# Layer 2 of the first tile of half 1 turned, its layer 3 on VectorE with a store of its own

### What is the reference?

```python
s = jnp.sum(e, axis=-1)                      # e: 512 x 39 x 64
z = s[:, ROW] * s[:, COL]                    # 512 x 741
h = jnp.concatenate([z, dense_ctx], axis=1)  # 512 x 757
h = jnp.maximum(h @ W_top1 + b_top1, 0.0)    # 512 x 512
h = jnp.maximum(h @ W_top2 + b_top2, 0.0)    # 512 x 256
y = h @ W_top3                               # 512 x 1
```

### What was edited?

Layer 2 of tile 0 of half 1 has its operands exchanged, so that its rows lie on the partitions. VectorE adds the bias and does relu and layer 3 for it, and the 128 results have a store of their own. The relu on ScalarE, the relu on VectorE and the layer 3 on TensorE for that tile are gone. For the last tile each 128 units of layer 2 are written to a bank of their own (`pair_ps` bank 0, `h1_ps` bank 3), and y to bank 2 of `h1_ps`; the copy and the last store handle 128 numbers.

```diff
-        h2 = sb("h2", [P, HIDDEN2 // P, HALF], fp32)
+        h2 = sb("h2", [P, HIDDEN2 // P, P], fp32)
-        biased = sb("biased", [P, 2, HIDDEN2], fp32)
-        weighted = sb("weighted", [P, 2, HIDDEN2], fp32)
-        y_tiles = sb("y_tiles", [P, 2], fp32)
+        biased = sb("biased", [P, 3, HIDDEN2], fp32)
+        weighted = sb("weighted", [P, 3, HIDDEN2], fp32)
+        y_tiles = sb("y_tiles", [P, 3], fp32)
...
-        def h2_ps(h, m):
-            return look_ps[:, m * HALF:(m + 1) * HALF] if h == 0 else turn_ps[:, 0:HALF] if m == 0 else pair_ps[:, 0, 0:HALF]
-        y_ps = look_ps[0:1, 0:HALF]
+        def h2_ps(tile):
+            return turn_ps[:, 0:HALF] if tile == 2 else look_ps[:, tile * HALF:(tile + 1) * HALF]
+        def h2_last_ps(m):
+            return h1_ps[:, 3, 0:P] if m else pair_ps[:, 0, 0:P]
+        y_ps = h1_ps[0:1, 2, 0:P]
...
             sp.wait_ge(y_ready[1], 1)
-            sp.dma_start(out[HALF:, :].rearrange("b a -> a b"), y[:, :]).then_inc(out_stored, 16)
-            sp.wait_ge(out_stored, 32)
+            sp.dma_start(out[HALF:HALF + P, :], y_tiles[:, 2:3]).then_inc(out_stored, 16)
+            sp.wait_ge(y_ready[2], 1)
+            sp.dma_start(out[HALF + P:, :].rearrange("b a -> a b"), y[:, :]).then_inc(out_stored, 16)
+            sp.wait_ge(out_stored, 48)
...
             # ScalarE, end of its program
             relu1_tile(0)
-            relu2(0, 0)
             relu1_tile(1)
-            relu2(1, 0)
+            relu2(0)
             copy_y()
...
             def layer2(t):
                 cols = slice(HALF + t * P, HALF + (t + 1) * P)
-                for m in range(2):
+                for m in range(1 + t):
+                    units = slice(m * P, (m + 1) * P)
                     for k in range(HIDDEN1 // P):
                         if m == 0 and k % 2 == 0:
                             pe.wait_ge(h1_ready[1 + t][k // 2], 1)
-                        last = nc.tensor.matmul(h2_ps(1, m)[:, t * P:(t + 1) * P], w2_sb[:, k, m * P:(m + 1) * P],
-                                                h1[:, k, cols], start=(k == 0), stop=(k == HIDDEN1 // P - 1),
-                                                skip_group_check=True)
+                        if t == 0:
+                            last = nc.tensor.matmul(h2_ps(2), h1[:, k, cols], w2_sb[:, k, :], start=(k == 0),
+                                                    stop=(k == HIDDEN1 // P - 1), skip_group_check=True)
+                        else:
+                            last = nc.tensor.matmul(h2_last_ps(m), w2_sb[:, k, units], h1[:, k, cols], start=(k == 0),
+                                                    stop=(k == HIDDEN1 // P - 1), skip_group_check=True)
                     last.then_inc(layer2_done[1], 1)
...
             # TensorE, end of its program
             layer2_turned(1, 3)
             layer2(0)
             layer1_tile(1)
-            layer3(0)
             layer2(1)
-            layer3(1)
+            layer3()
...
-            def top_of_half0():
+            def top_of_tiles(half, tiles):
                 dve.wait_ge(top_loaded, 16)
-                dve.wait_ge(layer2_done[0], 2)
-                for m in range(2):
-                    step(nc.vector.tensor_tensor(biased[:, m, :], h2_ps(0, m), top_sb[:, 0, :], ALU.add))
+                dve.wait_ge(layer2_done[half], len(tiles))
+                for k in tiles:
+                    step(nc.vector.tensor_tensor(biased[:, k, :], h2_ps(k), top_sb[:, 0, :], ALU.add))
                 dve.wait_ge(dve_steps, chain[0])
-                for m in range(2):
-                    nc.vector.scalar_tensor_tensor(weighted[:, m, :], biased[:, m, :], 0.0, top_sb[:, 1, :], ALU.max, ALU.mult,
-                                                   accum_out=y_tiles[:, m:m + 1]).then_inc(y_ready[0], 1)
+                for k in tiles:
+                    nc.vector.scalar_tensor_tensor(weighted[:, k, :], biased[:, k, :], 0.0, top_sb[:, 1, :], ALU.max, ALU.mult,
+                                                   accum_out=y_tiles[:, k:k + 1]).then_inc(y_ready[half], 1)
...
             # VectorE, end of its program
             relu1_tile(0)
-            top_of_half0()
-            relu2(0, 1)
+            top_of_tiles(0, [0, 1])
+            top_of_tiles(1, [2])
             relu1_tile(1)
-            relu2(1, 1)
+            relu2(1)
```

More of the change, by code:

```diff
@@ L160, in build @@
         warm = sb("warm", [P, 1], fp32)
-        y = sb("y", [1, HALF], fp32)
+        y = sb("y", [1, P], fp32)
         h1_ps = ctx.enter_context(nc.psum_tensor("h1_ps", [P, 4, 512], fp32))
@@ L209, in build @@
         layer2_done = [sem(f"layer2_done_{h}") for h in range(2)]
-        h2_ready = [[sem(f"h2_ready_{t}_{m}") for m in range(2)] for t in range(2)]
+        h2_ready = [sem(f"h2_ready_{m}") for m in range(2)]
         layer3_done = sem("layer3_done")
-        y_ready = [sem(f"y_ready_{h}") for h in range(2)]
+        y_ready = [sem(f"y_ready_{k}") for k in range(3)]
         def half_of_group(g, half):
@@ L288, in _ @@
             sp.wait_ge(y_ready[0], 2)
-            sp.dma_start(out[0:HALF, :].rearrange("(p t) a -> p (t a)", t=2), y_tiles[:, :]).then_inc(out_stored, 16)
+            sp.dma_start(out[0:HALF, :].rearrange("(p t) a -> p (t a)", t=2), y_tiles[:, 0:2]).then_inc(out_stored, 16)
             sp.wait_ge(y_ready[1], 1)
-            sp.dma_start(out[HALF:, :].rearrange("b a -> a b"), y[:, :]).then_inc(out_stored, 16)
-            sp.wait_ge(out_stored, 32)
+            sp.dma_start(out[HALF:HALF + P, :], y_tiles[:, 2:3]).then_inc(out_stored, 16)
+            sp.wait_ge(y_ready[2], 1)
+            sp.dma_start(out[HALF + P:, :].rearrange("b a -> a b"), y[:, :]).then_inc(out_stored, 16)
+            sp.wait_ge(out_stored, 48)
         @block.gpsimd
@@ L375, in relu1_tile, with relu2 @@
                   .then_inc(h1_ready[1 + t][0], 1)
[L377 to L380, removed]
+            def relu2(m):
+                act.wait_ge(layer2_done[1], 2 + m)
+                nc.scalar.activation(h2[:, m, :], h2_last_ps(m), ACT.Relu, bias=consts_sb[:, F_B2 + m:F_B2 + m + 1])\
+                  .then_inc(h2_ready[m], 1)
             def copy_y():
-                act.wait_ge(layer3_done, 2)
-                nc.scalar.activation(y[:, :], y_ps, ACT.Copy).then_inc(y_ready[1], 1)
+                act.wait_ge(layer3_done, 1)
+                nc.scalar.activation(y[:, :], y_ps, ACT.Copy).then_inc(y_ready[2], 1)
             make_weights(0)
@@ L599, in layer2_turned @@
                     pe.wait_ge(h1_ready[0][k // 2], 1)
-                last = nc.tensor.matmul(h2_ps(0, m), h1[:, k, m * P:(m + 1) * P], w2_sb[:, k, :], start=(k == 0),
+                last = nc.tensor.matmul(h2_ps(m), h1[:, k, m * P:(m + 1) * P], w2_sb[:, k, :], start=(k == 0),
                                         stop=(k == HIDDEN1 // P - 1), skip_group_check=True)
@@ L611, in layer2, with layer3 @@
                             pe.wait_ge(h1_ready[1 + t][k // 2], 1)
-                        last = nc.tensor.matmul(h2_ps(1, m)[:, t * P:(t + 1) * P], w2_sb[:, k, m * P:(m + 1) * P],
-                                                h1[:, k, cols], start=(k == 0), stop=(k == HIDDEN1 // P - 1),
-                                                skip_group_check=True)
+                        if t == 0:
[4 more added lines that the diff above has]
+                                                    stop=(k == HIDDEN1 // P - 1), skip_group_check=True)
                     last.then_inc(layer2_done[1], 1)
-            def layer3(t):
-                if t == 0:
-                    pe.wait_ge(y_ready[0], 2)
+            def layer3():
                 for k in range(HIDDEN2 // P):
[L621 to L624, removed]
+                    pe.wait_ge(h2_ready[k], 1)
+                    last = nc.tensor.matmul(y_ps, consts_sb[:, F_W3 + k:F_W3 + k + 1], h2[:, k, :], start=(k == 0),
+                                            stop=(k == HIDDEN2 // P - 1), skip_group_check=True)
                 last.then_inc(layer3_done, 1)
@@ L899, in relu1_tile, with relu2 @@
                   .then_inc(h1_ready[1 + t][1], 1)
[L901 to L904, removed]
-            def top_of_half0():
+            def relu2(m):
+                dve.wait_ge(layer2_done[1], 2 + m)
+                nc.vector.tensor_scalar(h2[:, m, :], h2_last_ps(m), consts_sb[:, F_B2 + m:F_B2 + m + 1], 0.0, ALU.add, ALU.max)\
+                  .then_inc(h2_ready[m], 1)
+            def top_of_tiles(half, tiles):
                 dve.wait_ge(top_loaded, 16)
-                dve.wait_ge(layer2_done[0], 2)
-                for m in range(2):
-                    step(nc.vector.tensor_tensor(biased[:, m, :], h2_ps(0, m), top_sb[:, 0, :], ALU.add))
+                dve.wait_ge(layer2_done[half], len(tiles))
+                for k in tiles:
+                    step(nc.vector.tensor_tensor(biased[:, k, :], h2_ps(k), top_sb[:, 0, :], ALU.add))
```

(6 more changed lines are left out.)

### What did one profiled run look like?

The page is one execution under the profiler, slowest core; times in us unless marked ns, Lnnn a source line. Parts: engine busy times, 40 slices in busy tenths (PEclk is TensorE's granted clock), DMA queues, the critical chain, the costliest instruction groups (busy, mean ns, idle before and its releaser), DMA issues.

```text
span 66.8 us, 1065 instructions
## 1 busy us (share of the span) xinstructions
PE 60.9 (91%) x340; PEld 34.9 (52%) x340; DVE 45.4 (68%) x106; ACT 36.1 (54%) x78; POOL 38.4 (57%) x44
## 2 busy tenths in 40 slices
PE   2999999879959993999999999999999999999970
PEld 1332232121213241644656776678778888998830
DVE  4439958999999899999998965076552641285120
ACT  0854999999997897442979840500345200222110
POOL 1288688688688688688688688688687500000000
PEclk9999999999999999999999999999999999999999
DMA  0699999999999999999998211011021100000000
GB/s 0 142 371 368 386 376 385 378 392 389 378 359 404 373 383 381 383 378 374 363 375 289 61 29 29 20 33 26 20 44 25 20 20 0 0 0 10 0 0 1
DMA packets 6217, 13.31 MB, mean 199 GB/s; under 512 B 1714, under 2 KB 2355, under 8 KB 6212
## 3 DMA queue, kind: packets, MB, share of 16 engines
q1 hardware_dynamic: 4610, 11.85, 48.9%
q0 software_dynamic: 1280, 1.31, 7.2%
q10 hardware_dynamic: 322, 0.08, 0.5%
HBM read 13.23 MB, written 0.00 MB: 198 GB/s over the span
## 4 chain that ended last, share of the span: by engine, by line
PE 57%; POOL 16%; DMA 11%; issue 6%; DVE 6%; ACT 1%
PE h_ps L580 31%; POOL gathered L298 16%; DMA gathered<-large,gid_sb 8%; PE look_ps L600 6%; PE pair_ps L554 4%; DVE row_sums L803 3%; PE turn_ps L612 3%; DMA gid_sb<-gather_ids 3%; PE pair_ps L612 3%; PE h_ps L590 3%; PE turn_ps L529 2%; DVE large_sums L845 1%; PE look_ps L622 1%; PE look_ps L519 1%; PE pair_ps L489 1%
## 5 line engine op out<-in xcount | busy, mean ns | idle before, releaser
L298 POOL DMA_INDIRECT gathered<-large,gid_sb x40 | 38.2, 954 | 14.4 <-issue 11.9
L580 PE MATMUL h_ps<-z,w_sb 128*128 128x256 f32 (+2 forms) x88 | 22.6, 391 | 1.0 <-DVE z L881 1.0
L803 DVE TENSOR_REDUCE row_sums<-tables_sb 128x16 f32<-128x1024 f32 (+3 forms) x17 | 18.8, 1126 | 1.1 <-DMA tables_sb<-tables 1.0
L580 PEld LDWEIGHTS h_ps<-z,w_sb 128*128 128x128 f32 (+2 forms) x88 | 15.4, 190 | 4.8 <-issue 1.8
L333 ACT ACTIVATE onehot<-h_ps,consts_sb 128x1024 bf16<-128x1024 f32 x14 | 15.1, 1112 | 1.4 <-PE h_ps L480 1.4
L454 PE MATMUL pair_ps<-zeros 128*128 128x512 bf16 x36 | 10.6, 391 | 0.0
L881 DVE TENSOR_TENSOR z<-pair_ps,left 128x256 f32<-128x256 f32 (+1 forms) x11 | 4.5, 421 | 4.6 <-ACT left L366 4.5
L366 ACT ACTIVATE left<-pair_ps 128x256 f32<-128x256 f32 x12 | 4.2, 381 | 3.9 <-PE pair_ps L554 3.7
L353 ACT ACTIVATE sums_t<-turn_ps 128x256 bf16<-128x256 f32 x9 | 3.2, 381 | 5.3 <-PE turn_ps L529 3.8
L480 PE MATMUL h_ps<-row_query,match_w 32*128 32x512 bf16 x28 | 5.7, 400 | 0.0
L454 PE MATMUL turn_ps<-zeros 128*128 128x512 bf16 x10 | 4.4, 631 | 1.2 <-DVE zeros L922 1.2
(11 more groups left out here) (70 smaller groups left out, 63.7 us busy)
## 6 DMA issues: line engine op xcount, KB each, us to landing
tables_sb<-tables SPq DMA_DIRECT2D x6, 640.0 KB, 8.8
tables_sb<-tables SPq DMA_DIRECT2D x7, 512.0 KB, 8.0
w_sb<-w SPq DMA_DIRECT2D x6, 256.0 KB, 7.7
gathered<-large,gid_sb POOLq DMA_INDIRECT x40, 2.4
tables_sb<-tables SPq DMA_DIRECT2D x2, 320.0 KB, 8.3
w_sb<-w SPq DMA_DIRECT2D x1, 512.0 KB, 7.1
sel_sb<-selectors SPq DMA_DIRECT2D x2, 192.0 KB, 7.6
rid_sb<-row_ids SPq DMA_DIRECT2D x1, 256.0 KB, 3.1
```

Source lines behind the costliest of these rows:

```text
L298: pool.indirect_dma_start(out=gathered[:, t, n, :], out_offset=None, in_=large[n], in_offset=bass.IndirectOffsetOnAxis(ap=gid_sb[:, k:k + ...
L580: last = nc.tensor.matmul(h1_units(half, m), w1_sb[0:rows, c, m * P:(m + 1) * P], z[0:rows, c, cols], start=(n < 2 and m % 2 == 0), stop=( ...
L803: step(nc.vector.tensor_reduce(row_sums[:, f0:f1, 0:blocks], tables_sb[:, a:b, :].rearrange("p (f c) d -> p f c d", c=blocks), op=ALU.add, ...
```

### How long did it take before?

| | |
|---|---|
| time, median of 3 | 68.41 us (68.4 to 68.5) |
| profiled execution, its own time | 68.63 us |
| its span | 66.8 us |
| TensorE busy | 60.9 us (91% of the span) |
| VectorE busy | 45.4 us (68%) |
| ScalarE busy | 36.1 us (54%) |
| GpSimd busy | 38.4 us (57%) |
| granted TensorE clock | 1.0 of full speed |

### What happened to the run time?

The edit cost 4.0% of the run time.

| | before | after |
|---|---|---|
| time, median of 4 | 68.45 us (68.4 to 68.66) | 71.31 us (71.17 to 72.33) |
| ratio | | 1.0404, interval 1.0368 to 1.044 |
| profiled execution, its own time | 68.63 us | 71.41 us |
| its span | 66.8 us | 69.6 us |
| y copy starts | 64.91 us | 64.32 us |

One execution after (72.33 us) and a few in the experiments ran in a slower state of the chip; the medians count them, the ratios leave them out.

A forecast was written before the change was run, and what follows sets the result against it. TensorE was taken to bound the stretch where the change acts (61.54 to 64.07 us). 68.41 - 0.5 (TensorE's row) - 0.05 (copy of y) = 67.86, say 67.88 us, range 67.65 to 68.2; faster 0.86.

The forecast's parts named there:

- The step that failed: Kernel's end: the extra store, issued some 3 us before the last one, should have landed before it; no cost given.
- The way to be slower that the prediction named: VectorE's new pair delays last tile's relu 1 over 0.6 us, small packets hold up last store: near 68.6 us; slower 0.05.
- TensorE's row, the gain: TensorE, last tile's layer 1 end to layer 2 end: losing the first tile's 0.53 us layer 3 saves 0.5 us.
- The third product: Last tile's layer 2 on TensorE: waits for VectorE's relu half until about 62.06 us; two products run before, from 61.55.
- The turned layer 2: First tile's layer 2 on TensorE: streams the same number of columns, so ends where it did, near 60.6 us.
- The copy of y: Tail after layer 3: copies 128 columns for 256 and may give 0.05 us more.
- VectorE's hole: VectorE idle until 61.58 us: new add (0.38) and weighted sum (0.42 us) fit, running from 60.68 to about 61.55.

### Why was the prediction wrong?

**The main cause of the loss.** The change adds a store of 128 rows of 4 bytes that lie next to each other in HBM, and it lands (its semaphore has its full count) 7.75 us after its issue. It is issued at 61.47 us, so the kernel's closing wait ends at 69.22 us. The store of y, issued last at 64.61, would have ended it near 65.7: without the new store it lands 1.1 us after its issue. Without the new store, with all else of the change kept, the kernel took 67.77 us, for 71.31 with it. With such a store added to the kernel before, and nothing else but a semaphore for each store, it took 70.84 us for 68.44.

**The step that failed** was "The extra store is issued some 3 us before the last one and should have landed before it." The 3 us were right (3.14 measured). The landing was given no price and stands in no term of the sum. The nearest store in the kernel before, 128 rows of 8 bytes, lands 3.2 us after its issue; the new one, with half the bytes, took over twice as long. The way to be slower that the prediction named had these small packets in it, but as a hindrance to the last store (68.6 us) and not as what the end itself waits for. Even a landing after 3 us would have left only 1.2 us of room before the store of y landed (4.2 us from the one issue to the other landing). And a store form that is quick by itself didn't land in time either: with the new store's rows put 64 bytes apart, or made 8 bytes wide, the changed kernel took 68.62 us, as one DMA engine was busy with a 16 KB instruction load of 2.65 to 2.85 us and its share of the store landed 0.5 to 0.6 us after the store of y. So of the 3.5 us some 2.7 go with the slow form, and the rest mostly with that one engine.

**TensorE's row, the gain.** The forecast was 0.5 us: layer 3 of the first tile (0.53 us) leaves TensorE's row, and of the last tile's eight layer-2 products two run in the wait for VectorE's half of the layer-1 relu. Measured from the end of layer 1 to the end of layer 2: 2.53 us before, 2.14 after, so 0.39. The third product was to begin 0.52 us after the end of layer 1 and began 0.58 after (61.91 us), 0.11 us after that relu ended. The two products ahead of it had filled the time, as the first of their four records took 0.21 us to the next one's start, for 0.11 in a running row. The six products from the third on took 1.56 us, for 1.5 in the forecast.

**The turned layer 2** was to cost TensorE the same: 1.73 us for 1.79, 0.06 us less. **The copy of y** was to give 0.05 us: 0.27 for 0.37 us, 0.1 less. Together with the 0.39 that is 0.55 us, the sum that was forecast for the compute, but by luck: 0.11 us too little in one step met 0.06 and 0.05 too much in two others. (The copy of y starts 0.59 us earlier in the profile; 0.14 of that was there before the change acts, as layer 1 of the first tile starts at 56.74 us for 56.88.) The medians without the new store, 67.77 for 68.37 us, differ by 0.6 us, and the ratio of 0.9926 (0.99 to 0.9952) gives 0.5 (0.33 to 0.68).

**VectorE's hole.** The new add and weighted sum were to run from 60.68 to about 61.55, just ahead of the layer-1 relu of the last tile. They ran from 60.55, and the relu followed at 61.37, 0.04 us after layer 1 ended, as before. That step was right, though the add took 0.42 us and not 0.38: the 0.76 us of the two adds before, which the prediction halved, overlap.

**What is shown of the store, and what isn't.** Rows of 4 bytes next to each other landed 7.1 us after the issue with no other store ahead of them (the profiled execution took 70.67 us), and 7.8 us in another tensor behind one. The same rows 64 bytes apart, and rows of 8 bytes next to each other, had fifteen of their sixteen completions in after 2.2 and 2.75 us; the sixteenth, at 4.85 and 4.8 us, had waited for the instruction load. So neither the count of rows, nor the 4 bytes by themselves, nor the store ahead makes it slow, but 4-byte rows packed together. Shifting the 8-byte rows by 32 bytes left fifteen completions at 2.8 us. What it is in the packing stays open: the number of writes in one piece of memory (16 of them in 64 bytes, for 8), two writes that meet in the same 8 bytes, or more DMA engines in each 64 bytes than with 8-byte rows. No run separates them. The Trainium skill (DMA: Bandwidth & Descriptors, "Specifications") says that a transfer below 512 B is done as a read-modify-write. No run here shows a read-modify-write. Rows of 4 and of 8 bytes are both far below 512 B, and the first landed over 4 us later, so being below 512 B alone did not make this store slow.

### What carries over to other kernels?

A result store near the end belongs to the critical path by its landing, not by its issue: look at the end of the span against the end of the last instruction, and at the closing wait, before anything that is "issued early enough" is called free. In this kernel a column of results that lies one to a partition was the expensive form: two values per partition (8 bytes) landed some 4 us sooner than one, where no DMA engine was held up. Give every store a semaphore of its own when you profile, as one shared counter put the wait down to the wrong store.

### What did the runs show of the hardware that was not expected?

- A store of 128 contiguous rows of 4 bytes to HBM completed in 7.1 to 7.8 us in three kernels, one of 8 bytes in 2.8 to 3.1 us where no engine was held up. The packets of both start within 0.2 us (for the 4-byte rows from 62.31 to 62.50 us, all but the share of the one engine with the instruction load), so nearly all the time is behind them.
- While the slow store lands, another one is late too: y's store landed 2.0 us after its issue in the kernel before with the 4-byte store added, and 1.1 us without (in the changed kernel without its first store 1.8 us).
- A 16 KB instruction load comes in this tail, as one packet. It took 0.95 us in the kernel before, with and without the added store, 1.1 us in the changed kernel without its first store, and 2.65 to 3.1 us in the five others, and where a 128-row store had a share left at that time, one share of nine packets started only when the load was over (64.86 us for a load that ended at 64.87). With the quick forms of the second store this share was what the end waited for, 0.5 to 0.8 us after the store of y had landed, and they took 68.6 to 68.9 us instead of 67.8. Why the load is short in some kernels and long in others wasn't tried.
